# Attention over edges: the scores of a step are made and turned before the marking and spreading of the step after it

### What is the reference?

```python
h = jnp.einsum('nf,fhd->nhd', x, W)
a_src = jnp.sum(h * att_src, axis=-1)
a_dst = jnp.sum(h * att_dst, axis=-1)
e = jax.nn.leaky_relu(a_src[src] + a_dst[dst], NEG_SLOPE)
e_max = jax.ops.segment_max(e, dst, num_segments=N)
e_exp = jnp.exp(e - e_max[dst])
denom = jax.ops.segment_sum(e_exp, dst, num_segments=N)
alpha = e_exp / (denom[dst] + 1e-16)
msg = h[src] * alpha[:, :, None]
out = jax.ops.segment_sum(msg, dst, num_segments=N)
```

### Which lines change?

At the end of body k VectorE now makes the scores of step k+2, ahead of marking step k+3; before, they were made at the start of body k+1, behind that marking. TensorE likewise turns them ahead of spreading the scores of step k+3. The scores of step 1 are made and turned ahead of the loop. Since the turn no longer follows the spreading, `take_spread` gets a wait of its own, for the matmul of `spread_scale(k)`, and the load of `dst_row` waits for `mark_first` in place of `scores`.

```diff
             for k in range(NS):
                 if k == 1:
                     sp.wait_ge(taken, 1)
-                elif k >= 2:
-                    sp.wait_ge(scored, 2 * k - 2)
+                elif k == 2:
+                    sp.wait_ge(scored, 2)
+                elif k > 2:
+                    sp.wait_ge(first_ready, 2 * k - 5)
@@ VectorE
             scale_less_one(0)
+            scores(1, 1, 0)
 
             def body(k, s, i):
                 nxt = later(1, k, s, i)
-                if has(1, k):
-                    scores(*nxt)
                 pairs0 = mark_first(k, 0)
                 weigh(k, s, 0)
                 if has(1, k):
                     scan_chunks(*nxt)
                 if has(2, k):
+                    dve.wait_ge(scale_spread, k + 1)
                     take_spread(k + 2, (s + 2) % SLOTS)
@@ VectorE, end of the body
                 mark_further(k, 0, pairs0)
                 mark_further(k, 1, pairs1)
+                if has(2, k):
+                    scores(*later(2, k, s, i))
                 if has(LEAD, k):
                     mark_t(*later(LEAD, k, s, i))
@@ TensorE
             turn_max(0)
+            turn_scores(1)
 
             def body(k, s, i):
-                if has(1, k):
-                    turn_scores(k + 1)
                 pairs0 = body_pairs(pe, mem, 2 * k)
@@ TensorE, end of the body
                 further_tiles(k, s, 0, pairs0)
                 further_tiles(k, s, 1, pairs1)
+                if has(2, k):
+                    turn_scores(k + 2)
                 if has(LEAD, k):
                     spread_scores(*later(LEAD, k, s, i), slot_read)
```

### Where does the old version spend its time?

The page is one execution under the profiler, slowest core; times in us unless marked ns, Lnnn a source line. Parts: engine busy times, 40 slices in busy tenths (PEclk is TensorE's granted clock), DMA queues, the critical chain, the costliest instruction groups (busy, mean ns, idle before and its releaser), DMA issues. The chain is left out here.

```text
span 3997.7 us, 54347 instructions
## 1 busy us (share of the span) xinstructions
PE 3106.8 (78%) x13452; PEld 2307.1 (58%) x13453; DVE 1823.4 (46%) x3470; ACT 823.5 (21%) x1397; POOL 2075.1 (52%) x2020
## 2 busy tenths in 40 slices
PE   5478788888888674999914899999999874649991
PEld 4255565666666463666603778888888632425550
DVE  4466676666666652111156334444445425311114
ACT  5100000000000131322201323322322232113330
POOL 0677777777666055222204777777777400543330
PEclk8678888888888855999957999999999997669996
DMA  4455545544444124222235555555554201232225
GB/s 146 132 156 147 155 143 150 148 141 138 119 120 117 67 71 175 82 79 77 79 134 172 156 150 154 149 156 155 155 146 145 77 0 44 79 122 85 84 84 203
DMA packets 313072, 489.04 MB, mean 122 GB/s; under 512 B 54845, under 2 KB 212862, under 8 KB 312702
## 3 DMA queue, kind: packets, MB, share of 16 engines
q0 software_dynamic: 95232, 263.59, 22.3%
q1 hardware_dynamic: 199308, 194.22, 15.6%
q10 hardware_dynamic: 18388, 29.78, 2.2%
HBM read 404.96 MB, written 82.42 MB: 122 GB/s over the span
## 5 line engine op out<-in xcount | busy, mean ns | idle before, releaser
L808 POOL DMA_INDIRECT room<-h_table,src_idx x784 | 865.8, 1104 | 301.7 <-issue 235.2
L1850 POOL DMA_INDIRECT em_msg<-xn_table,src_idx x784 | 777.5, 992 | 368.2 <-issue 238.5
L1031 PE MATMUL at_ps<-room,at_member 128*128 128x264 f32 x2336 | 668.9, 439 | 34.9 <-DVE at_member L822 17.7
L1031 PEld LDWEIGHTS at_ps<-room,at_member 128*128 128x128 f32 x2336 | 476.6, 213 | 169.1 <-DVE room L915 47.1
L1931 PE MATMUL em_psa<-em_msg,em_member 128*128 128x256 f32 x2336 | 520.3, 379 | 1.2 <-DVE acc L1881 1.2
L1931 PEld LDWEIGHTS em_psa<-em_msg,em_member 128*128 128x128 f32 x2336 | 443.8, 190 | 61.9 <-DVE acc L1881 1.6
L1924 PE MATMUL em_pse<-em_We,em_attr_t 128*128 128x256 f32 x1552 | 377.9, 399 | 55.9 <-DVE em_msg L1875 55.9
L1875 DVE TENSOR_TENSOR em_msg<-em_pse,em_msg 128x1024 f32<-128x1024 f32 x196 | 230.6, 1218 | 325.1 <-DMA em_msg<-xn_table,src_idx 325.1
L1924 PEld LDWEIGHTS em_pse<-em_We,em_attr_t 128*128 128x128 f32 x1552 | 302.4, 200 | 108.9 <-DVE em_msg L1875 66.5
L1977 ACT ACTIVATE em_msg<-em_msg 128x1024 f32<-128x1024 f32 x196 | 207.4, 1058 | 713.2 <-DVE em_msg L1875 706.1
L1624 POOL DMA_INDIRECT y_table<-room,m0e_dest x112 | 107.4, 959 | 336.2 <-DVE room L1645 324.7
(11 more groups left out here) (362 smaller groups left out, 3734.2 us busy)
## 6 DMA issues: line engine op xcount, KB each, us to landing
at_dst_row<-dst_flat SPq DMA_DIRECT2D x98, 512.0 KB, 4.5
em_attr<-in_edge_attr_dram SPq DMA_DIRECT2D x97, 512.0 KB
room<-x_sorted SPq DMA_DIRECT2D x57, 516.0 KB, 3.4
room<-h_table,src_idx POOLq DMA_INDIRECT x784
at_resets<-reset_flat SPq DMA_DIRECT2D x784, 8.0 KB
m0c_rows<-y_table ACTq DMA_DIRECT2D x7, 1792.0 KB, 7.9
em_msg<-xn_table,src_idx POOLq DMA_INDIRECT x784
m1c_rows<-y_table ACTq DMA_DIRECT2D x7, 1792.0 KB, 10.2
```

Source lines behind the costliest of these rows:

```text
L808: pool.indirect_dma_start(msg[:, s, j, :], None, mem.h_table[:, :], bass.IndirectOffsetOnAxis(ap=mem.src_idx[:, c:c + 1].bitcast(u32), axi ...
L1031: ins = nc.tensor.matmul(ps_a[:, which, 0:MSG], member[which][:, j, :], msg[:, s, c, :], start=(j == 0), stop=False)
L1850: pool.indirect_dma_start(msg[:, s, j, :], None, mem.xn_table[:, :], bass.IndirectOffsetOnAxis(ap=mem.src_idx[:, c:c + 1].bitcast(u32), ax ...
```

### How long did it take before?

| | before |
|---|---|
| time, median of 3 | 4003.86 us (3995.03 to 4005.48) |
| profiled execution, time | 3999.39 us |
| profiled execution, span | 3997.7 us |
| PE busy | 3106.8 us (78%) |
| DVE busy | 1823.4 us (46%) |
| POOL busy | 2075.1 us (52%) |
| mean granted TensorE clock | 0.86 |
| attention, first to last gather issued | 136.1 to 1295.0 us |
| first to last `scores` of the 49 steps | 158.2 to 1326.5 us |

### Did it help?

New time over old: 1.0077, so slower.

The kernel after took 4031.22 us (median of 8 runs, 4028.1 to 4036.86) against 4002.85 us before (8 runs): a ratio of 1.0077, with a 95% interval of 1.0066 to 1.0088. It is slower: the medians lie 28 us apart, and 1.0077 of 4002.85 us is some 31 us more. The profiled execution has a span of 4031.3 us, against 3997.7 us.

A forecast was written before the change was run, and what follows sets the result against it. The prediction took the gathers to bound the attention loop up to about 900 us, and TensorE's sequence with its issue gaps behind that. A 3.4 us loss less a 9 us gain gave -5.6 us: 3998 us, range 3976 to 4016 us.

The forecast's parts named there:

- landed rows wanted early cost 3.4 us, once: While gathers set the attention loop's pace, wanting landed rows ahead of the marking delays it 3.4 us, paid once.
- The gain of 0.45 us a step on TensorE, in some 20 steps: Behind the last landing that binds, moving the turn behind dense matmuls saves TensorE 0.45 us a step, 9 us in all.
- VectorE's wait for the turned scores would come back elsewhere: Behind 900 us, this 27.5 us wait mostly goes, but returns at the wait for the scale's matmul or the crossing.
- TensorE's sequence would set the late pace: Behind about 900 us the attention loop sets its own pace, with TensorE's sequence and its issue gaps the longest part.
- The way in which it would end slower: Late marks hold up TensorE's spreading in some six early-half steps, 3.4 us each, 20 us without later gain: 4024 us.

### Why was the prediction wrong?

**Main cause.** The time ended at 1.0077 of before (some 31 us slower, where a change of -5.6 us was forecast) because VectorE's marks now stand behind the making of the scores. The marks say which edges of a batch belong to a tile of 128 nodes; TensorE multiplies them with the destinations' scores (the spreading), and its sequencer waits for them. Two effects make it up. With nothing added but the wait for landed rows ahead of the marking, the kernel was 1.0032 of before, 13 us, all lost by step 21 of 49. With nothing added but two operations of the scores' size ahead of the marking, it was 1.0067 of before, and its trace shows 17 us more at the last step, 14.6 us of it from step 29 to 48. With the scores made early but TensorE's transpose of them put back behind the spreading it took 1.0083 of before, as much as the whole change. With one more transpose ahead of the spreading it took 1.0005, nothing that could be measured.

**The step that failed first: landed rows wanted early cost 3.4 us, once.** The prediction let the loop follow the gathers later by the marking's own length (3.4 us) and had this paid one time. It measured some 14 us. What moved behind the landing was not the marking alone but also the spreading on TensorE, which follows the marks. Around the landing of step 4's rows the way from the start of its scores to the next body's first sums grew from 3.5 to 8.1 us, 4.6 us instead of 3.4. And it was not paid in one step: with the wait alone the loop was 8.3 us behind in step 4, 11.7 in step 8, 15.5 in step 13 and 16.0 in step 21, and then no more. While VectorE still waits for rows, the next landing sets the next step anew, and work that used to fill the wait no longer does. The gathers ended later too: the last one of step 13 by 5.4 us in the kernel after and by 8.5 us with the wait alone (2 us of each at the first gather). That the wait costs nothing once the rows have landed ahead was right: with the wait alone steps 30 to 45 took 27.11 us against 27.09.

**The step that was left out: the score operations in front of the marks.** The sum gave them no price; VectorE did wait up to 2.9 us a step for the turned scores (the scores transposed by TensorE). That idle time lies behind the marks, and what counts is what lies ahead of them. In a late step (the end of body 38 of 49) the first mark came 1.46 us later: two operations (0.38 and 0.29 us), and an idle 0.98 us before the mark. In it VectorE's sequencer reads the ranges of the tiles (its records run from 1125.43 to 1126.63 us); before, it did so under an operation of 1.28 us. The spreading then took 6.55 us instead of 5.81 us, though every mark was made before its matmuls ran. The records of TensorE's sequencer show why. At the first mark's wait it did nothing from 1126.71 to 1127.48 us, when the mark ended at 1127.43 us; before, it went on without a stop. Its work for the second mark of the batch (first record ahead of that wait) began 0.66 us ahead of the first matmul of the spreading before (1104.61 against 1105.27 us), and 0.09 us behind it after (1129.44 against 1129.35 us): 0.75 us lost, which matches the 0.74 us that this spreading grew. Of bodies 21 to 45, the 16 in which the sequencer stood at the first mark (0.71 to 0.98 us) lost 0.65 to 0.98 us in the spreading, and the nine in which it did not lost 0.09 us at most; in steps 30 to 45 the mean is 0.69 us a step. The Trainium skill, "Perfetto Trace Analysis", section "Sequencer Loop", says that a sequencer pushes engine instructions into a queue and executes control instructions itself. The trace agrees: register records of the spreading stand up to 3 us ahead of its first matmul, and stop where the mark is missing.

**The gain of 0.45 us a step on TensorE, in some 20 steps.** Taking the transpose of the scores (the turn) out of the start of the body was to save TensorE between 0.20 and 0.88 us a step. In steps 30 to 45 the stretch from the end of the spreading to the first matmul of the next body went from 1.30 to 1.22 us, a gain of 0.08 us, and the turn cost 0.13 us in its new place. The 0.47 us of the turn had run while the sequencer was loading the ranges for the next body: without the turn the same stretch is one idle gap of about 1.0 us. In steps 3 to 20 that stretch shrank by 0.31 us, but the way to the spreading, with the turn in it, grew by 0.44 us. So there was no gain in either half.

**VectorE's wait for the turned scores would come back elsewhere, and TensorE's sequence would set the late pace.** Both were right, and the second is why late marks cost time there. The wait for the turned scores went, and the one ahead of the copy of the spread scores took its place, 41.7 us in 23 waits up to 900 us and 36.1 us in 13 behind it.

**The way in which it would end slower.** The prediction named late marks that hold up the spreading anew in several early steps, 4024 us. That is the early half of what happened, and it named the right engine. It priced six steps at 3.4 us, 20 us in all, where 13 to 14 were measured. The late half, in the stretch where only gains had been counted, was not in it.

### What carries over to other kernels?

Before an operation is moved earlier on an engine, list what now stands behind it, and follow those to the engine that waits for them: idle time behind a hand-over does not pay for work put ahead of it. A wait that was hidden because other work stood in front of it is no longer hidden when it stands in front, and in a loop paced by transfers that is paid more than once. Where an engine's matmuls are small and its sequencer computes an address for each, ask when the sequencer can start, and not whether the data are there when the matmul runs.

### What did the runs show of the hardware?

One small transpose more on TensorE in each of 46 steps, in front of the matmuls for which its sequencer computes addresses (0.13 us each), cost nothing that could be measured (1.0005, 0.9995 to 1.0015): the stretch behind it got 0.1 us shorter as the stretch ahead of it got 0.11 us longer.

The issue of a gather on GpSimd mostly takes 0.95 us, and with 0.30 us between two of them the 16 of a step would take 20 us; they took about 22. Of the gathers in the trace before, 147 had no VectorE operation over them (but for their first 0.2 us), and none of those was longer than 1.2 us; of the 47 that lay over `above` and `shift` of `shift_scores`, 98% were. In the first 14 steps 34 gathers were longer than 1.2 us before, 45 after, and 54 with the wait alone, and all 224 gathers of these steps together took 238.4, 241.9 and 245.0 us. The marks do not fall on the gathers more often: 42 gathers of these steps had one over them before, 36 after, and 38 with the wait alone. But 8 of the 42 were longer than 1.2 us, and 16 of the 36 and 15 of the 38. No run took the collisions away, so how much of the early loss is theirs stays open.
